# Stage joins of a two-layer decoder kernel: moments at stage ends, later clearing of semaphores, and other places for products of zeros

## The edit

Semaphores of a stage are cleared when the next stage is set up, without a second meeting of all engines, except between layer 0 and mamba and at the very end. The moments of x and the power move from the start of cross-attention and attention to the end of the stage before (`Tail`); attention takes its second power itself, at its start. The end of cross-attention goes tile by tile in banks of its own. Products of zeros are put at the ends of mamba, cross-attention and attention and at the start of the experts, are fewer at the start of attention, and are taken out of layer 0 and out of the start of mamba.

```diff
+    def begin_stage(self):
+        if self.ended:
+            self.nc.clear_and_free_semaphores(self.ended)
+        self.ended = []
+        return self.nc.Block()
+
     def end_stage(self):
-        self.nc.clear_and_free_semaphores(self.sems)
+        self.ended, self.sems = self.sems, []
+
+    def clear(self):
+        self.nc.clear_and_free_semaphores(self.ended)
         self.nc.all_engine_barrier(sem_only=True)
-        self.sems = []
+        self.ended = []
...
+class Tail:
+    def vector(self, e, wait_for, banks):
+        core = self.core
+        for t in range(NT):
+            wait_for(e, t)
+            e.tensor_tensor(core.x[:, t, :], core.x[:, t, :], banks[t], ALU.add).then_inc(self.s_add, 1)
+            e.wait_ge(self.s_add, t + 1)
+            e.bn_stats(core.stats[:, t, :], core.x[:, t, :]).then_inc(self.s_stats, 1)
+        for t in range(NT):
+            e.wait_ge(self.s_stats, t + 1)
+            e.bn_aggr(core.mv[:, t, :], core.stats[:, t, :]).then_inc(self.s_mv, 1)
+        e.wait_ge(self.s_mv, NT)
+        var = core.mv[:, :, 1]
+        e.tensor_scalar(core.ve[:], var, LN_EPS, None, ALU.add).then_inc(self.s_ve, 1)
+        if self.kind == "both":
+            e.wait_ge(self.s_ve, 1)
+            e.scalar_tensor_tensor(core.ve2[:], core.ve[:], LN_EPS, var, ALU.mult, ALU.add).then_inc(self.s_ve, 1)
+
+    def gpsimd(self, e):
+        core = self.core
+        both = self.kind == "both"
+        of, to = (core.ve2, core.rstd2) if both else (core.ve, core.rstd)
+        e.wait_ge(self.s_ve, 1 + both)
+        e.tensor_tensor(to[:], of[:], core.minus_half[:, 0:NT], ALU.pow).then_inc(self.s_rstd, 1)
...
 cross-attention, tensor:
-                    if at == shut(b):
-                        turn(b, "att", (s_no, UPB // VU * (b + 1)))
-                    if at == shut(b) + 1:
-                        e.wait_ge(s_late, 32)
-                        e.wait_ge(s_aT, b + 1)
-                        project(b, "out", wo, KD, of_norm)
                 if at % (2 * CU) == 0 and 0 < at <= 2 * NU:
                     turn_maxima(at // (2 * CU) - 1)
+                if at >= 2 * (NU + LAG) - 1:
+                    core.keep_busy(e, 3, S_BANKS[0])
+            e.wait_ge(s_no, UPB // VU)
+            for j in range(NT):
+                for k in range(KD):
+                    mm = e.transpose(ps[:, TURNED[j], k * P:(k + 1) * P], norm[:, j, k * P:(k + 1) * P], core.ident[:])
+                mm.then_inc(s_at, 1)
+            e.wait_ge(s_late, 32)
+            e.wait_ge(s_mT, NU)
+            for j in range(NT):
+                e.wait_ge(s_aT, j + 1)
+                for k in range(KD):
+                    mm = e.matmul(ps[:, OUT[j], 0:D], normT[:, k, j * P:(j + 1) * P], wo[:, k, :], start=(k == 0),
+                                  stop=(k == KD - 1))
+                mm.then_inc(s_po, 1)
+            core.keep_busy(e, 8, S_BANKS[1])
...
 cross-attention, vector (start and end):
-            behind.vector(e, B - 1)
...
+            tail.vector(e, lambda e, t: e.wait_ge(s_po, t + 1), [ps[:, OUT[t], 0:D] for t in range(NT)])
...
 layer 0, tensor (four places):
-            core.keep_busy(e, 14, 0)
...
-            core.keep_busy(e, 6, 0)
             nf4.tensor_mean(e)
-            core.keep_busy(e, 8, 0)
...
-            core.keep_busy(e, 8, 3)
             turn_tiles("ffn", norm, (s_fn, NT))
...
 mamba, tensor (start, end) and vector (end):
-            core.keep_busy(e, 10, 5)
             turn()
-            core.keep_busy(e, 4, 5)
...
+            core.keep_busy(e, 8, 2)
             project()
+            core.keep_busy(e, 8, 2)
...
-            for t in range(NT):
-                e.wait_ge(s_o, t + 1)
-                e.tensor_tensor(core.x[:, t, :], core.x[:, t, :], ps[:, OUT + t, 0:D], ALU.add).then_inc(s_x, 1)
+            tail.vector(e, lambda e, t: e.wait_ge(s_o, t + 1), [ps[:, OUT + t, 0:D] for t in range(NT)])
...
 attention, gpsimd (start), tensor (start, end), vector (start):
-            behind.gpsimd(e, 0)
+            e.tensor_tensor(rstd1[:], core.ve[:], core.minus_half[:, 0:NT], ALU.pow).then_inc(s_rstd1, 1)
...
-            core.keep_busy(e, 14, AV[1])
+            core.keep_busy(e, 4, AV[1])
...
-            core.keep_busy(e, 2, AV[1])
             e.wait_ge(s_n, NT)
...
+            core.keep_busy(e, 2, AV[1])
+            e.wait_ge(s_rstd1, 1)
...
+            core.keep_busy(e, 6, SCORES[0])
...
-            behind.vector(e, 0)
-            e.wait_ge(behind.s_rstd, behind.done)
...
 experts, tensor (start):
+            core.keep_busy(e, 14, UP[1])
             e.wait_ge(s_n, 1)
...
+            core.keep_busy(e, 3, UP[1])
             e.wait_ge(s_T, 1)
```

More of the change, by code:

```diff
@@ L35, in __init__ @@
         self.ctx = ctx
-        self.sems = []
+        self.sems, self.ended = [], []
         self.s_out = nc.alloc_semaphore(name="out_stored")
@@ L104, in gpsimd, with __init__ @@
             e.tensor_tensor(to[:, a], of[:, a], core.minus_half[:, a], ALU.pow).then_inc(self.s_rstd, 1)
+class Tail:
+    def __init__(self, core, name, kind="layer"):
+        self.core, self.kind = core, kind
+        self.s_add, self.s_stats, self.s_mv = (core.sem(name + "_tail_" + n) for n in ("added", "stats", "moments"))
+        self.s_ve, self.s_rstd = core.sem(name + "_tail_variances"), core.sem(name + "_tail_rstds")
+    def vector(self, e, wait_for, banks):
[20 more added lines that the diff above has]
+        e.tensor_tensor(to[:], of[:], core.minus_half[:, 0:NT], ALU.pow).then_inc(self.s_rstd, 1)
 class Norm:
@@ L207, in stage_cross_1 @@
                         rounds["stack", b, m, c] = len(rounds)
-            if at == shut(b):
-                rounds["att", b] = len(rounds)
-            if at == shut(b) + 1:
-                rounds["out", b] = len(rounds)
         if at % (2 * CU) == 0 and 0 < at <= 2 * NU:
@@ L221, in stage_cross_1 @@
         stats, mv, ve, rstd = core.stats, core.mv, core.ve, core.rstd
-        ahead = Ahead(core, tag, core.x, "both")
-        behind = Ahead(core, tag + "last", core.x, "layer", B - 1)
+        tail = Tail(core, tag, "both")
         norm, normT = sb("ln_n", [P, NT, D]), sb("ln_nT", [P, KD, T])
@@ L250, in stage_cross_1 @@
         s_gc, s_gt, s_rs, s_no = sem("group_copied"), sem("group_turned"), sem("inverse_sums"), sem("group_done")
-        s_aT, s_add = sem("attT_ready"), sem("x_added")
+        s_at, s_aT, s_po = sem("att_turned"), sem("attT_ready"), sem("x_projected")
+        TURNED, OUT = (S_BANKS[0], S_BANKS[1]), (S_BANKS[2], RING_BANK)
         whole = sb("whole", [P, 2, 2 * NT, 8])
@@ L287, in emptied @@
                 return s_ro["qk".index(kind)], 3 * (i + 1)
-            return {"norm": s_nT, "q": s_raw[0], "k": s_raw[1], "v": s_vc, "max": s_mT, "att": s_aT,
-                    "out": s_add}[kind], i + 1
+            return {"norm": s_nT, "q": s_raw[0], "k": s_raw[1], "v": s_vc, "max": s_mT}[kind], i + 1
         def take_bank(e, r):
@@ L301, in where @@
             return b, h, h // HG, h % HG * PITCH, h % HG * n + h // HG % n
-        block = ctx.enter_context(nc.Block())
+        block = ctx.enter_context(core.begin_stage())
         @block.sync
@@ L317, in _ @@
         def _(e):
-            behind.gpsimd(e, B - 1)
             e.tensor_copy(ident16[:], core.ident[:]).then_inc(s_id, 1)
@@ L332, in _ @@
                     ins.then_inc(s_bo, 1)
-            for b in range(B - 1):
-                ahead.gpsimd(e, b)
+            tail.gpsimd(e)
         @block.tensor
@@ L544, in _ @@
                             copy_stack(b, 0, c)
-                    if at == shut(b):
-                        copy_turned(b, "att", s_aT)
                 if at % (2 * CU) == 0 and 0 < at <= 2 * NU:
                     copy_maxima(at // (2 * CU) - 1)
+            for j in range(NT):
+                e.wait_ge(s_at, j + 1)
+                e.activation(normT[:, :, j * P:(j + 1) * P],
+                             ps[:, TURNED[j], 0:D].rearrange("p (k t) -> p k t", k=KD), ACT.Copy).then_inc(s_aT, 1)
         @block.vector
         def _(e):
[L551 to L557, removed]
             def normalise(b):
-                if b == B - 1:
-                    e.wait_ge(behind.s_rstd, behind.done)
                 for t in (2 * b, 2 * b + 1):
@@ L686, in _ @@
                             copy_stack(b, c)
-                    if at == shut(b) + 1:
-                        add(b)
+            e.wait_ge(s_bo, 1)
+            tail.vector(e, lambda e, t: e.wait_ge(s_po, t + 1), [ps[:, OUT[t], 0:D] for t in range(NT)])
 class CrossInputs:
@@ L1923, in stage_mamba_1 @@
         behind = Ahead(core, "m1last", core.x, "layer", B - 1)
+        tail = Tail(core, "m1")
         normed, lnT = sb("normed", [P, NT, D]), sb("ln_T", [P, KD, NT, WIDE])
@@ L2385, in stage_attention_1 @@
         mv, rstd1, rstd2 = core.mv, core.rstd, core.rstd2
-        behind = Ahead(core, "a1last", core.x, "both")
+        s_rstd1 = core.sem("a1_rstd1")
```

(1 more changed line is left out.)

## What the kernel has to compute

```
layer 0: x += attention(layernorm(x))            16 heads of 16
         x  = mix(x, cross attention of the context)
         x += ffn(layernorm(x))                   weights quantised to NF4 and back, 704 wide
layer 1: x += mamba(layernorm(x))                 8 heads of 64, state 128, convolution of 4
         x += cross_attention(layernorm(x), ctx)  32 heads of 8, rope over two positions
         x += moe(layernorm(x))                   an own block: rmsnorm, attention of 32 heads of 128,
                                                  residual, rmsnorm, 8 of 32 experts and a shared one
```

## Baseline

| what | value |
|---|---|
| time, median of 3 | 374.01 us (374.01 to 391.83) |
| profiled execution, its own time | 375.34 us |
| its span (slowest core, core 1) | 373.6 us |
| spans of the 8 cores | 361.6 to 373.6 us |
| mean granted clock of the cores | 0.904 to 0.947 |
| TensorE busy | 316.4 us (85%) |
| VectorE, ScalarE, GpSimd busy | 220.6, 193.5, 89.1 us |
| products of zeros | 123 records, 32.4 us |

### Profiler output for the unedited kernel

How to read it: one execution, slowest core, us unless ns; L and a number is a source line. 1 busy time by engine, 2 the same in 40 slices (tenths; PEclk the granted TensorE clock), 3 DMA queues, 4 the chain that set the end, 5 groups by cost and what they waited for, 6 DMA issues and landing times. The chain is left out here.

```text
span 373.6 us, 5622 instructions; the slowest of 8 cores (361.6 to 373.6 us)
## 1 busy us (share of the span) xinstructions
PE 316.4 (85%) x1994; PEld 218.8 (59%) x1994; DVE 220.6 (59%) x511; ACT 193.5 (52%) x375; POOL 89.1 (24%) x102
## 2 busy tenths in 40 slices
PE   5996999998978987766996978596979999499996
PEld 2643655555946766443542433374779987388885
DVE  2579799526525993428675650238867663568631
ACT  1146599715519996523435684113454754486641
POOL 3432200001012574006000000014475571114210
PEclk9567799989999999968998698899989999779999
DMA  6243300156030000006996000076000000399000
GB/s 176 64 105 79 78 2 2 31 182 252 2 99 1 2 1 3 0 0 213 275 360 251 2 2 0 2 258 297 0 2 2 0 2 0 117 326 403 2 0 14
DMA packets 14501, 33.66 MB, mean 90 GB/s; under 512 B 4931, under 2 KB 6793, under 8 KB 13450
## 3 DMA queue, kind: packets, MB, share of 16 engines
q1 hardware_dynamic: 14474, 33.31, 26.9%
HBM read 30.97 MB, written 0.14 MB: 83 GB/s over the span
## 5 line engine op out<-in xcount | busy, mean ns | idle before, releaser
L56 PE MATMUL ps<-nothing 128*128 128x512 bf16 x123 | 32.4, 403 | 5.6 <-PEq L70 3.8
L2258 DVE SCALAR_TENSOR_TENSOR m_acc<-ps,m_conv_w,m_acc 128x256 f32<-128x256 f32 x47 | 21.0, 479 | 8.8 <-ACT m_acc L2171 7.7
L574 DVE TENSOR_REDUCE x_nmax<-ps 128x2 bf16<-128x512 f32 x32 | 20.1, 685 | 10.3 <-PE ps L350 10.3
L104 POOL TENSOR_TENSOR row_rstd<-row_var,minus_half 128x2 f32<-128x2 f32 x4 | 2.8, 696 | 94.0 <-DVE row_var L94 94.0
L2607 ACT ACTIVATE a_prob<-a_prob,a_nmax 128x128 f32<-128x128 f32 (+1 forms) x32 | 14.3, 448 | 21.0 <-DVE a_nmax L2687 20.9
L2023 PE MATMUL ps<-m_ln_T,m_win 128*128 128x262 f32 (+1 forms) x96 | 23.1, 387 | 1.4 <-DVE m_acc L2258 1.2
L56 PEld LDWEIGHTS ps<-nothing 128*128 128x128 bf16 x123 | 11.4, 102 | 18.9 <-issue 9.0
L887 PE MATMUL ps<-nf_steps,nf_take 128*64 128x384 bf16 (+1 forms) x192 | 19.9, 326 | 1.3 <-DVE nf_steps L1045 0.9
L2023 PEld LDWEIGHTS ps<-m_ln_T,m_win 128*128 128x128 f32 x96 | 17.5, 189 | 5.1 <-DVE m_acc L2258 2.1
L486 ACT ACTIVATE x_probT<-ps 128x512 f32<-128x512 f32 x32 | 17.3, 593 | 4.2 <-PE ps L366 3.9
L1045 DVE TENSOR_SCALAR nf_steps<-nf_both,nf_levels 128x1280 bf16<-128x1280 bf16 (+1 forms) x36 | 19.4, 577 | 0.2
(11 more groups left out here) (391 smaller groups left out, 838.8 us busy)
## 6 DMA issues: line engine op xcount, KB each, us to landing
e_we<-in_experts SPq DMA_DIRECT2D x3, 1536.0 KB, 12.4
a_wq<-in_a_wq SPq DMA_DIRECT2D x8, 512.0 KB, 14.0
a_wo<-in_a_wo SPq DMA_DIRECT2D x8, 512.0 KB, 14.3
a_wq<-in_experts SPq DMA_DIRECT2D x2, 1536.0 KB, 11.0
a_wo<-in_experts SPq DMA_DIRECT2D x2, 1536.0 KB, 17.9
nf_both<-nf_raw SPq DMA_DIRECT2D x12, 176.0 KB, 3.2
m_win<-in_m_winT SPq DMA_DIRECT2D x2, 1024.0 KB, 8.4
a_wk_wv_rot<-in_experts SPq DMA_DIRECT2D x1, 1536.0 KB, 21.5
```

Source lines behind the costliest of these rows:

```text
L56: e.matmul(self.ps[:, bank, :], self.nothing[:], self.nothing[:, None, :].to_broadcast([P, 4, P]), start=True, stop=True)
L574: e.tensor_reduce(nmax[:, c % 2, :, col], score_bank(n).rearrange("p (j k) -> p j k", j=2), AX.X, ALU.max, negate=True).then_inc(s_nm, 1)
L2258: ins = e.scalar_tensor_tensor(out, chan[:, :, HIST - back:WIDE - back], conv_w[:, c, TAPS - 1 - back:TAPS - back], out, ALU.mult, ALU.add)
```

## Forecast, written ahead of the run

The change was taken to act at the joins of the five stages, where one chain runs through all engines, and to hang equally on the granted clock. Terms -1.1 - 2.3 - 1 + 2.5 = -1.9 gave 372 us, range 365 to 379.

## Measured

The edit cost 1.2% of the run time.

The changed kernel is slower: ratio of its time to that of the kernel before 1.0117, 95% interval 1.007 to 1.0165, some 4.4 us on 374.01 us. The forecast was 372 us, a little faster.

The account below looks back on a forecast made before the run.

Parts of the forecast that it names:

- Mamba pays about 2.5 us: Mamba's start: without zeros TensorE idles about 4.5 us, the clock falls, and a low stretch of 6 to 8 us costs 2.5 us.
- The first stage loses nothing: First stage (layer 0): it already showed 8.00 us of full work at 0.50 clock despite its zeros, so 0 change.
- The experts gain 2.3 us from a full clock: Start of mixture of experts: work of 5.00 us at clock 0.57 takes 2.9 us at full clock; net -2.3 us.
- The other joins gain 1 us: Remaining stage joins: moments move to the end of the stage before and barriers go, -1 us.
- Cross-attention into attention gains 1.1 us: That join: about 1.5 us from moments, power and barrier, 1.6 us from the projection, less 2.0 us for twelve zeros: -1.1 us.
- At worst slower: Strongest way to slower: mamba's clock low some fifteen microseconds, cross-attention's end zeros at half clock: about 382 us; slower by over 2%: 0.12.

## Afterwards

### Why the prediction was wrong

The forecast was 372 us; the kernel became 1.2% slower, its cores' mean span 4.1 us longer (cores with a granted clock of 0.90 or more, as all spans here). The main cause is the products of zeros taken out of layer 0 and of mamba's start: taken out of the kernel before and nothing else changed, they cost 3.5 us of span (2.3 to 4.4); put back into the changed kernel they give 4.9 us (3.4 to 6.3). The second is the moments of x at mamba's end: put back to the start of cross-attention, the span is 3.7 us shorter (2.3 to 5.0), of which chance has a part, as layer 0, which that edit does not touch, was 1.5 us shorter too in the profiled execution. These intervals overlap, so which of the two is larger is not settled; that each costs time is. With both put back the change gains 3.4 us of span over the kernel before, so its other parts work; that it shortens the time of the slowest core is not shown. The parts are measured on different cores and runs and need not add up.

- *Mamba pays about 2.5 us, since TensorE idles at its start and the clock falls.* Right in mechanism: TensorE idles for 4.90 us, the granted clock is 0.52 (1.2 GHz for nearly all of it) over the next microseconds instead of 1.00, and mamba is 2.2 us longer with the zeros alone taken out of the kernel before. That the size fits is partly luck: the low stretch was taken as 6 to 8 us, and lasted 10 to 14. The Trainium skill, "TensorE: Matmul & The Clock Gate", section "What's actually happening", says that "the default state is throttled, and activity releases the throttle"; the trace agrees on core 4: with ten products of zeros in the same idle time the clock stays at 1.00 (12.55 of 14.00 us busy). It does not hold as simply on the slowest core of the same execution, whose TensorE counts as busy for 8.00 of 8.00 us at 0.50 in layer 0. The measurement decides there.
- *The first stage loses nothing, as it was at half clock early in spite of its zeros.* Not a safe reading, and probably wrong. It was taken from the slowest core, the one with 30.7 us at half clock in that stage; the seven others had 3.4 to 13.7 us. In the same eight microseconds, 16 to 24, where the slowest core had 0.50, core 2 of the same execution had (length, busy us by engine, granted clock, DMA):

```profile
16.00:24.00 8.00, 4.11 (x25) 1.91 (x26) 7.51 (x16) 2.43 (x2) 3.83 (x2) 1.00 0.55 124
```

  Without zeros layer 0 ends 1.2 us later (95.1 to 96.3 us, medians of 24 and 40 cores of eight executions), and more often past 98 us, which counts in a time that the slowest core sets. But the kernel before, with only these zeros taken out, shows no loss there in its profiled execution (96.28 to 96.16 us), so this part stays open.
- *The experts gain 2.3 us from a full clock.* Wrong, and the largest term missed: 0.1 us in the median of the stage. The clock did stay up, and the first group's products started within 2.6 us instead of 4.4. But the next group's weights are split by ScalarE and VectorE at their own pace, and TensorE waited 1.27 us for them, and 0.35 us in the third group. That TensorE was busy for 5.00 of 5.00 us did not mean that the stage gains what TensorE gains: the second group's weights were ready 11.1 us into the stage, only 1.4 us before TensorE at half clock came to them, and by the fourth group the median core has 0.1 us left.
- *The other joins gain 1 us.* Wrong in sign from mamba into cross-attention. The moments only changed places, but the next stage's weight load starts with its block, and now starts 1.96 us behind the last addition instead of 0.90 (1.52 us with the moments put back, as eight products of zeros stand there too). Small row transfers are issued behind that load in one queue, and the first shifted scores wait for them: 8.5 us instead of 4.0. Held back 4.9 us more, the load made cross-attention 4.6 us longer; issued from ScalarE's queue, the rows came with a wait of 1.5 us, but their issues then took the time of ScalarE, and nothing was gained. By the Trainium skill, "DMA: Bandwidth & Descriptors", section "Queues, rings and completion order", SP and ScalarE own rings of their own and each DMA engine takes turns between them; that agrees with the rows' 7.1 us from issue to scores, instead of 11.7. The joins have a gain that was not in the sum by name: the zeros put at mamba's end keep its end at full clock (0.62 before, 1.00 after, over nine microseconds on core 4).
- *Cross-attention into attention gains 1.1 us.* The mechanism was right: on core 4 the projection takes 1.97 us instead of 3.61, twelve zeros stand on the path (the transposes start 1.74 us behind the division instead of 0.15), and the normalisation starts 2.1 us earlier against the last division. The size, 1.1 us in the median of eight cores, is luck in part: four of them had no half clock there to win back, and gained 0.5 us. From the addition to the normalisation it is 1.40 us shorter, of which attention as a whole kept 0.9 us on the three cores with one stretch of 3.4 us at half clock in it (78.6 us instead of 79.5), and nothing on the three with 6.8 to 10.2 us (80.2 to 80.9 us); why the clock fell there for longer was not tried.
- *At worst slower, through mamba at half clock for fifteen microseconds and zeros at half clock on the path, 382 us.* The first of the two came: mamba's half clock lasted 10 to 14 us. The second did not: the zeros at the end of cross-attention ran at full clock (twelve in 2.75 us).

What stays open: why the weight load is shorter when the moments are put back (37.4 against 39.3 us), so that the join costs more than the shift of its start; and how the cost of the missing zeros divides between mamba (2.2 us) and layer 0, as no run puts back one without the other.

### What to carry to other kernels

Work that only changes places across a stage boundary is not free when something else starts with the boundary: look at the first transfer of the next stage, and at what waits behind it in its queue. Before a product of zeros is taken out, look at the clock just behind it on all cores: the slowest core of one execution can be the exception. A stretch at half clock is worth what the next wait leaves of it, and that wait can be for another engine.

### What the runs showed of the hardware

After 4.9 us of idle TensorE the half clock outlasted the idle time by far: on core 4 it lasted from 97.8 to 111.4 us, though TensorE was at work again from 101.28 us on and busy for 9.14 of the 10.14 us that were left of it. Two DMA issues on ScalarE took 1.17 us of that engine's time, about as much as two exponentials of 512 columns (1.08 us).
